# One core, attention and a mixture of experts: another order of ScalarE, VectorE, GpSimd, stores and row buffers in the attention loop, and the routing's steps dealt over four tiles of the shared expert in place of six

## The diff under test

The hunks that are left out give one semaphore in place of two (`zeroed` for `trash_zeroed` and `filled`, `consts2` for `iotas_ready`) and adapt an address check.

- Stores and fills: 4 fills, not 8, are issued before the attention loop, the other nine of the first half in tiles 1 to 9 and the second half from tile 12 on, not 11. The values of each batch are put in place by four transfers at a time, one batch before the loop and one in each of tiles 1 to 3. The store of the layernormed tile and the next load of `x` change places at the start.
- ScalarE: in an attention tile the conversion of the expert weights and the guess for the next layernorm stand ahead of the write of the queries, and the high part of the second layernorm stands behind the copy of the turned output. GpSimd and VectorE are ordered to match; the moments of a tile are taken one tile earlier.
- In the last six attention tiles (n above LAST_Q, which is 25) the turned probabilities are made and copied in two parts, high and low, and the product with the values starts on the high part.
- Buffers: 12 rows, not 8, have a buffer of their own ahead of the ring of 6; the last expert's weights, which share the space of the four new ones, wait until these are scattered. The broadcast load of the down biases (2304 KB) is issued at shared tile 20, not 16.
- Routing: the steps that stood in shared tiles 0 to 5 stand in tiles 0 to 3.

```diff
@@ -39,7 +39,7 @@
 ROW = D + META
 XROW = 2 * D
 RBUF = ROW + TOPK
-RING, FRONT = 6, 8
+RING, FRONT = 6, 12
 FILLS = 13
 FILL = SLOTS // FILLS
 HI, LO = 0, 1
@@ -176,7 +176,7 @@
         delta_s = pro(B * SK)
         HALF = TB // 2
         FIRST = TB + 1
-        FIRST_FILLS, SECOND_FILLS = 8, 11
+        FIRST_FILLS, SECOND_FILLS = 4, 12
         LAST_Q = TILES - KB - 3
         stat0 = pro(FIRST * 6).rearrange("p (t c) -> p t c", t=FIRST)
         mv0 = pro(FIRST * 2).rearrange("p (t c) -> p t c", t=FIRST)
...
@@ -191,9 +191,12 @@
             return cut(arena, "ffn", words, dt)
 
         NX1, NMETA = 3, 4
-        front_rows = arena[:, FFN0:FFN0 + FRONT * RBUF].rearrange("p (i n) -> p i n", i=FRONT)
+        FRONT_1 = 8
+        FRONT_2 = FRONT - FRONT_1
+        front_rows = arena[:, FFN0:FFN0 + FRONT_1 * RBUF].rearrange("p (i n) -> p i n", i=FRONT_1)
+        more_rows = arena[:, FFN0 - FRONT_2 * RBUF:FFN0].rearrange("p (i n) -> p i n", i=FRONT_2)
         downb = ffn(PLACES * D).rearrange("p (e n) -> p e n", e=PLACES)
-        assert FRONT * RBUF <= PLACES * D
+        assert FRONT_1 * RBUF <= PLACES * D
         RING0 = cuts["ffn"]
         ring_rows = ffn(RING * RBUF).rearrange("p (i n) -> p i n", i=RING)
         ffn(-RING * RBUF % 8)
@@ -210,7 +213,9 @@
 
         def row_buf(n):
 
-            return front_rows[:, n, :] if n < FRONT else ring_rows[:, (n - FRONT) % RING, :]
+            if n < FRONT_1:
+                return front_rows[:, n, :]
+            return more_rows[:, n - FRONT_1, :] if n < FRONT else ring_rows[:, (n - FRONT) % RING, :]
 
         def parts(row):
...
@@ -411,7 +417,12 @@
 
         def load_pair(eng, n):
 
-            bufs = front_rows[:, n:n + 2, 0:D] if n < FRONT else ring_rows[:, n - FRONT:n - FRONT + 2, 0:D]
+            if n < FRONT_1:
+                bufs = front_rows[:, n:n + 2, 0:D]
+            elif n < FRONT:
+                bufs = more_rows[:, n - FRONT_1:n - FRONT_1 + 2, 0:D]
+            else:
+                bufs = ring_rows[:, n - FRONT:n - FRONT + 2, 0:D]
             eng.dma_start(bufs, xrows[n:n + 2, :, D:XROW].rearrange("t p n -> p t n")).then_inc(pair_loaded[n // 2], 16)
 
         def reload_row(eng, n):
...
@@ -497,27 +508,25 @@
                     r = slice(j * DK, (j + 1) * DK)
                     for h in range(2):
                         sp.dma_start(kblk[r, h, :, :, j * SK:(j + 1) * SK], k_parts[r, h]).then_inc(kblk_ready, 16)
-                def place_values(u):
-                    sp.wait_ge(v_split, u + 1)
-                    for b in range(2 * u, 2 * u + 2):
-                        src = slice(b % 2 * SK, (b % 2 + 1) * SK)
-                        for j in range(2):
-                            r, c = slice(j * SK, (j + 1) * SK), slice(j * DK, (j + 1) * DK)
-                            for h in range(2):
-                                sp.dma_start(vblk[r, h, b, :, c], v_parts[src, h, u, :, c]).then_inc(vblk_ready, 16)
-
-                for f in range(FIRST_FILLS // 2):
+                def place_values(b):
+                    sp.wait_ge(v_split, b // 2 + 1)
+                    src = slice(b % 2 * SK, (b % 2 + 1) * SK)
+                    for j in range(2):
+                        r, c = slice(j * SK, (j + 1) * SK), slice(j * DK, (j + 1) * DK)
+                        for h in range(2):
+                            sp.dma_start(vblk[r, h, b, :, c], v_parts[src, h, b // 2, :, c]).then_inc(vblk_ready, 16)
+
+                for f in range(FIRST_FILLS):
                     fill(f)
                 sp.wait_ge(ln1_done, TB + 1)
                 sp.dma_start(xin[:, 0, :], x[TB + 2]).then_inc(xin_loaded[0], 16)
                 place_values(0)
-                for f in range(FIRST_FILLS // 2, FIRST_FILLS):
-                    fill(f)
+                sp.wait_ge(xlo_done, TB + 1)
+                store_x(sp, TB)
                 sp.wait_ge(ln1_done, TB + 2)
                 sp.dma_start(xin[:, 1, :], x[TB + 3]).then_inc(xin_loaded[1], 16)
-                for m in range(TB, TB + 2):
-                    sp.wait_ge(xlo_done, m + 1)
-                    store_x(sp, m)
+                sp.wait_ge(xlo_done, TB + 2)
+                store_x(sp, TB + 1)
                 for m in range(TB, TB + 2):
                     turn_x(sp, m)
...
@@ -531,7 +540,7 @@
                         for k in range(2):
                             sp.wait_ge(xrow_stored[k], 16 * 2)
                         load_pair(sp, 0)
-                    if m < TILES:
+                    if 1 <= n and m < TILES:
                         sp.wait_ge(xlo_done, m + 1)
                         store_x(sp, m)
                     if n + 1 < TILES:
@@ -540,7 +549,12 @@
                         sp.wait_ge(wst_split, n)
                         sp.dma_start(wstage[:, (n + 1) % 2, :], early_source(n + 1)
                                      ).then_inc(wstage_loaded[(n + 1) % 2], 16)
-                    if m + 2 < TILES:
+                    if n == 0:
+                        sp.wait_ge(ln1_done, m + 1)
+                        sp.dma_start(xin[:, m % 2, :], x[m + 2]).then_inc(xin_loaded[m % 2], 16)
+                        sp.wait_ge(xlo_done, m + 1)
+                        store_x(sp, m)
+                    if 1 <= n and m + 2 < TILES:
                         sp.wait_ge(ln1_done, m + 1)
                         sp.dma_start(xin[:, m % 2, :], x[m + 2]).then_inc(xin_loaded[m % 2], 16)
                     if m < TILES:
...
@@ -556,16 +570,15 @@
                         sp.wait_ge(nlo_done, n)
                         sp.dma_start(xrows[n - 1], xrow[:, (n - 1) % 2, :]).then_inc(xrow_stored[(n - 1) % 2], 16)
                     if n == TILES - 1:
-                        sp.wait_ge(filled, 16 * 2 * FILLS)
-                        sp.wait_ge(trash_zeroed, 32)
+                        sp.wait_ge(zeroed, 16 * (2 * FILLS + 2))
                         for k in range(2):
                             sp.dma_start(x1_rows[:, k, :], xrows[k, :, 0:D]).then_inc(x1_loaded[k], 16)
                             sp.dma_start(estage[:, k, :], late_source(k)).then_inc(estage_loaded[k], 16)
                         load_pair(sp, 2)
-                    if n == 1:
-                        place_values(1)
-                    if 2 <= n < 2 + FILLS - FIRST_FILLS:
-                        fill(FIRST_FILLS + n - 2)
+                    if 1 <= n < B:
+                        place_values(n)
+                    if 1 <= n < 1 + FILLS - FIRST_FILLS:
+                        fill(FIRST_FILLS + n - 1)
                     elif SECOND_FILLS <= n < SECOND_FILLS + FILLS:
                         fill(FILLS + n - SECOND_FILLS)
...
@@ -577,6 +590,8 @@
                     if n % 2 == 0 and m < FRONT + RING:
                         for k in range(2):
                             sp.wait_ge(xrow_stored[k], 16 * (m // 2 + 1))
+                        if m == FRONT_1:
+                            sp.wait_ge(gate_done, TILES)
                         load_pair(sp, m)
                     if n + 2 < TILES:
                         sp.wait_ge(y_done, n)
@@ -591,7 +606,7 @@
                             sp.dma_start(estage[:, c % 2, :], late_source(c + 2)).then_inc(estage_loaded[c % 2], 16)
                     sp.wait_ge(y_done, n + 1)
                     sp.dma_start(out[n * P:(n + 1) * P, :], yout[:, n % 2, :]).then_inc(y_stored[n % 2], 16)
-                    if n == 2 * FRONT:
+                    if n == 20:
 
                         sp.wait_ge(front_scattered, 32 * FRONT)
                         sp.wait_ge(turned, FRONT)
...
@@ -753,8 +768,8 @@
                     if n == 0:
                         act.wait_ge(kblk_ready, 16 * 8)
                         act.wait_ge(w_split, 3)
-                    if n == KB:
-                        act.wait_ge(vblk_ready, 16 * 16)
+                    if n == TB:
+                        act.wait_ge(vblk_ready, 16 * 4 * B)
                     act.wait_ge(wstage_loaded[n % 2], 16 * (n // 2 + 1))
                     act.activation(early_weights(n, HI), wstage[:, n % 2, :], ACT.Copy, scale=WSCALE)
                     act.activation(wstage[:, n % 2, :], wstage[:, n % 2, :], ACT.Copy, scale=WSCALE).then_inc(wst_hi, 1)
...
@@ -765,7 +780,12 @@
                         gate_out(n - 4)
                     act.wait_ge(pturn_done, n + 1)
                     act.wait_ge(att_done, n)
-                    act.activation(pT, probT_ps, ACT.Copy).then_inc(pT_ready, 1)
+                    if n <= LAST_Q:
+                        act.activation(pT, probT_ps, ACT.Copy).then_inc(pT_ready, 1)
+                    else:
+                        act.activation(pT[:, HI], probT_ps[:, HI], ACT.Copy).then_inc(pT_ready, 1)
+                        act.wait_ge(pturn_lo, n - LAST_Q)
+                        act.activation(pT[:, LO], probT_ps[:, LO], ACT.Copy).then_inc(pT_lo_ready, 1)
                     if n > LAST_Q + 1:
                         n_hi(n - 2)
                     if n == 0:
...
```

(118 more changed lines are left out.)

2 lines of the change are left out of this document (1 added, 1 removed).

## The program it belongs to

```python
def attention(query, ctx, tau, delta):            # B=4, S=1024, D=512, H=16 heads of 32, 64 keys
    q = split_heads(query @ Wq.T + bq); k = split_heads(ctx @ Wk.T + bk); v = split_heads(ctx @ Wv.T + bv)
    scores = (einsum('bhqd,bhkd->bhqk', q, k) * tau[:, None, None, None] + delta[:, None, None, :]) / sqrt(32)
    return merge_heads(softmax(scores) @ v) @ Wo.T + bo

def ffn(x):                                       # 8 experts, top 2, hidden width 512, and a shared expert
    shared = silu(x @ sh_up_w + sh_up_b) @ sh_down_w + sh_down_b
    scores = softmax(x @ gate_w.T)
    topk_w, topk_i = top_k(scores, 2); topk_w = topk_w / (topk_w.sum(-1) + 1e-20)
    comb = sum(one_hot(topk_i, 8) * topk_w)       # (tokens, experts)
    ye = silu(x @ up_w[e] + up_b[e]) @ down_w[e] + down_b[e]
    return sum_e(comb[:, e] * ye[e]) + shared

x = x + attention(layernorm(x), ctx_1024, condB_tau, fside)
x = x + ffn(layernorm(x))
```

## Where the time went without the edit

| | us |
|---|---|
| median of 3 runs | 1022.38 |
| the profiled execution, its own time | 1022.18 |
| its span | 1020.5 |
| PE busy | 940.0 (92%) |
| DVE busy | 585.0 (57%) |
| ACT busy | 520.7 (51%) |
| POOL busy | 485.2 (48%) |

### Profiler output for the unedited kernel

How to read it: one execution, slowest core, us unless ns; L and a number is a source line. 1 busy time by engine, 2 the same in 40 slices (tenths; PEclk the granted TensorE clock), 3 DMA queues, 4 the chain that set the end, 5 groups by cost and what they waited for, 6 DMA issues and landing times.

```text
span 1020.5 us, 22864 instructions
## 1 busy us (share of the span) xinstructions
PE 940.0 (92%) x8250; PEld 619.0 (61%) x8250; DVE 585.0 (57%) x1071; ACT 520.7 (51%) x931; POOL 485.2 (48%) x413
## 2 busy tenths in 40 slices
PE   4979999999999768999979999999999999999994
PEld 3435555555556445666757776767666666767672
DVE  5879898989877765775545543333333333333332
ACT  4667888888888765634434532323232332323230
POOL 6467777777776553257845103323232323323232
PEclk9989999999999998999989999999999999999998
DMA  9688998899986446479998657667666666666653
GB/s 318 194 237 226 278 284 198 260 271 295 267 248 167 124 135 197 156 259 349 373 380 268 232 127 108 105 106 100 114 97 107 102 100 107 104 107 103 110 77 50
DMA packets 233008, 189.85 MB, mean 186 GB/s; under 512 B 169795, under 2 KB 170310, under 8 KB 232774
## 3 DMA queue, kind: packets, MB, share of 16 engines
q1 hardware_dynamic: 213424, 144.56, 51.2%
q0 software_dynamic: 17792, 42.74, 22.0%
q10 hardware_dynamic: 1686, 1.09, 0.4%
HBM read 61.30 MB, written 91.40 MB: 150 GB/s over the span
## 4 chain that ended last, share of the span: by engine, by line
PE 64%; DVE 12%; ACT 9%; DMA 8%; issue 3%; POOL 2%; SPq 1%; DVEq 0%; ACTq 0%; POOLq 0%
PE psum L457 56%; DMA arena<-in_ffn_w 4%; ACT arena L768 3%; PE psum L449 3%; PE psum L1441 2%; PE psum L1599 1%; DMA arena<-in_wqT 1%; DVE arena L1180 1%; ACT arena L790 1%; DMA out<-arena 1%; PE psum L1444 1%; DVE small L1183 1%; DVE arena L1371 1%; ACT arena L648 1%; DVE psum L1193 1%
## 5 line engine op out<-in xcount | busy, mean ns | idle before, releaser
L457 PE MATMUL psum<-arena 128*128 128x256 f16 (+3 forms) x5496 | 764.8, 300 | 20.0 <-ACT arena L740 11.0
L457 PEld LDWEIGHTS psum<-arena 128*128 128x128 f16 (+1 forms) x5496 | 473.2, 98 | 281.9 <-issue 15.9
L1013 POOL DMA_INDIRECT out<-arena x78 | 121.0, 1551 | 323.5 <-DVE arena L1427 323.2
L862 ACT ACTIVATE arena<-arena 128x512 f32 x78 | 56.2, 722 | 172.0 <-DVE arena L1427 172.0
L1409 DVE CAST arena<-arena 128x512 f16<-128x512 f32 x78 | 33.3, 427 | 163.2 <-ACT arena L847 163.2
L847 ACT ACTIVATE arena<-psum,small 128x256 f32<-128x256 f32 x156 | 65.4, 470 | 114.3 <-PE psum L457 114.3
L1427 DVE SCALAR_TENSOR_TENSOR arena<-psum,arena 128x512 f32<-128x512 f32 x78 | 58.6, 751 | 95.6 <-PE psum L457 93.8
L449 PE MATMUL psum<-small,arena 128*128 128x128 f16 x1104 | 78.2, 219 | 5.4 <-POOL arena L881 2.3
L886 POOL TENSOR_TENSOR arena<-arena 128x1024 f16<-128x1024 f32 x32 | 68.0, 2126 | 25.9 <-ACT arena L667 25.9
L992 POOL DMA_INDIRECT sorted_rows<-arena x64 | 66.0, 1031 | 18.6 <-issue 9.7
L449 PEld LDWEIGHTS psum<-small,arena 128*128 128x128 f16 x1104 | 63.9, 98 | 17.2 <-issue 9.1
(11 more groups left out here) (156 smaller groups left out, 985.5 us busy)
## 6 DMA issues: line engine op xcount, KB each, us to landing
sorted_rows<-arena SPq DMA_DIRECT2D x26, 804.0 KB, 5.3
arena<-in_ffn_w SPq DMA_DIRECT2D x72, 256.0 KB, 4.1
xrows<-arena SPq DMA_DIRECT2D x32, 512.0 KB, 3.0
arena<-in_x SPq DMA_DIRECT2D x56, 256.0 KB, 4.3
arena<-xrows SPq DMA_DIRECT2D x32, 256.0 KB, 6.2
out<-arena SPq DMA_DIRECT2D x32, 256.0 KB, 5.2
x_parts<-arena SPq DMA_DIRECT2D x24, 256.0 KB, 3.3
arena<-xrows POOLq DMA_DIRECT2D x18, 256.0 KB, 6.5
```

The source lines that it names most:

```text
L457: last = eng.matmul(dst, lhs(a, k), rhs(c, k), start=(n == 0), stop=(n == 3 * KB - 1))
L862: act.activation(wbias[:, u, :], downb[:, bass.ds(place, 1), :].rearrange("p o n -> p (o n)"), ACT.Copy, scale=slot_meta[:, n % NMETA, u, ...
L1013: pool.indirect_dma_start(out=out[:, :], out_offset=bass.IndirectOffsetOnAxis(ap=slot_meta[:, n % NMETA, u, 0:1].bitcast(U32), axis=0), in ...
```

## Expected

PE, busy 92% of the span, was taken as the bound, so only its idle or low-clock time could go. Opening 6, steady tiles 7, last six tiles 2 and shared expert nothing net sum to 15 us: 1007 us, range 999 to 1016.

## Timing with the edit

Change in run time: +1.2%.

The changed kernel takes 1034.76 us (median of 4 runs, 1033.5 to 1038.72) against 1023.36 us before (4 runs). The ratio is 1.0119, with a 95% interval of 1.0092 to 1.0146: slower by 1.2%, where 1.5% faster was forecast. The profiled execution took 1035.91 us, with a span of 1034.2 us.

A forecast was written before the change was run, and what follows sets the result against it.

The forecast's parts named there:

- nothing net: Shared expert's stage: VectorE's lag from pressed routing set against earlier scatters and the moved bias load; counted as no gain.
- VectorE now waits for one load of x more in tile 0, so I count 6 us: Attention loop's opening: wait, gap and slow matmuls worth 9.3 us, lowered to 6 us for VectorE's extra load wait.
- The gap itself: Opening: PE stands still 5.47 us just before 68 us, read as a load of x queued behind four fills.
- The wait of 1.34 us for the values' transfers: Opening: PE's wait, part of the 9.3 us; the value transfers ahead of the loop are halved.
- fills in the DMA queues: Part of the strongest slower case: fills fill the DMA queues in tiles 1 to 9, helping give back the opening's gain.
- PE's own work bounds the tile: Steady attention tiles: once the wait for ScalarE's copy is gone, PE's work is the limit; 7 us counted.
- the step ahead of it: Steady tiles: weight conversion fills ScalarE's idle time, so its copy comes earlier; PE waited 10.6 us for it.
- The last six tiles: Last six attention tiles: copy of 1.78 us and product of 0.91 us overlap in halves by about 0.4 us, 2 us in all.
- earlier scatters and a later load of the biases: Shared expert: scatters start about 8 us earlier; bias load leaves where ScalarE starved and PE lost 6.24 us.
- VectorE falls behind PE by some 5 us: Shared expert, tiles 1 and 2: some 40 routing steps of about 0.44 us are pressed into fewer tiles.
- The last of these waits: Shared expert: PE's 6.24 us loss where ScalarE starved; the bias load moves away from that place.
- The strongest way to slower: Fills fill DMA queues, dense routing costs 7 us, later bias load stalls ScalarE: 1028 us; slower's chance 0.04.

## Looking back

### Why the prediction was wrong

The forecast was 1007 us, 15 us faster, from 6 us at the opening of the attention loop, 7 us in its steady tiles, 2 us in its last six tiles, and nothing net in the shared expert's stage. The measured time is 1034.76 us, 11.4 us slower than before. The main cause is one move inside the opening, which the forecast passed over: the high and low parts of blocks TB + 2 and TB + 3 of x (TB is 8) are made in attention tile 1, no longer in tile 0 (this is called the split below), and the first of them holds up the queue from which SyncE issues transfers. With this alone put back the kernel takes 1023.97 us, 10.8 us less, the same as before the change. The second is the denser routing: with this alone put back it takes 1029.38 us, 5.4 us less. With both put back it takes 1020.40 us, and the interval of its ratio to the kernel before, 0.9936 to 0.9993, lies under 1.

**"VectorE now waits for one load of x more in tile 0, so I count 6 us" is the step that failed.** The forecast counted 9.3 us for a wait, a gap and slow matmuls at the opening, and took 3 off for that load. PE's gap of 5.47 us went, and tile 1 is reached 7.3 us earlier. But what came to matter was the next load of x, in tile 1. GpSimd made the low part of TB + 2 behind that of query block 7, and so behind PE's projection of it, at 79.8 to 81.0 us. SyncE issues in program order and stood at the store of that block from 64.7 to 81.0 us. The load of x behind it was issued at 85.91 us, VectorE waited 7.34 us for it, and PE 8.26 us for VectorE. With the split put back SyncE issues that load at 71.87 us, and VectorE has no wait for a load before 100 us. The granted clock from 85 to 106 us was 0.76, against 0.98 with the split put back, so in part of that stretch, behind the idle time, PE was at the lower of its levels, 1.2 and not 2.4 GHz; the 12 matmuls behind the wait took 4.49 us where 2.75 is normal. Tiles 1 and 2 took 17.6 and 19.6 us, where they had taken 11.1 and 10.3, and tile 6 began 12.0 us late. The diff shows the move, and the chain from it to the load could be read in the code: what was priced was the load's place, not what SyncE must first wait for.

**The gap itself was misread too.** The forecast took it for a load of x behind four fills. VectorE waited only 1.16 us for such a load. It was ScalarE that stood, in the kernel before, until a store had landed; SyncE had issued two stores at 61.24 us behind the fills, and the buffer of the first is the one that the high part of TB + 2 (L648) is written to. The copy of the turned output (L790), on which PE's product at 70.22 us hangs, stood behind that in ScalarE's order. SyncE's rows and then ScalarE's:

```profile
61.24 2.54 SPq L423 DMA_DIRECT2D x_parts<-arena  x2
```

```profile
68.16 0.63 ACT L648 ACTIVATE arena<-arena 128x512 f16<-128x512 f32 x1 [5.42 <-DMA x_parts<-arena]
...
69.12 1.00 ACT L790 ACTIVATE arena<-psum 128x1024 f16<-128x1024 f16 x1
```

The change took the fills away from ahead of the stores and put the copy ahead of that high part. With the split back in tile 0, but behind the copy, the gap stays away (tile 1 at 69.65 us, against 75.29 before); which of the two did it no run isolates.

**The queue of SyncE.** The wait of 1.34 us for the values' transfers ahead of the loop is gone, but four of them in each of tiles 1 to 3 hold SyncE for 2.7 to 3.5 us a tile, and the forecast put that at nothing. With the split put back the opening is, in the main for this reason, still no faster than before: tile 6 starts at 128.50 us, against 128.02. With the transfers of two batches left out (their values are then missing), on top of the split and the routing put back, tile 6 starts at 123.15 us, and the kernel takes 1016.27 us against 1020.40; PE's wait of 2.00 us in tile 4 becomes 0.24. The forecast named fills in the DMA queues as the danger. The fills were in all these runs; 32 KB transfers in the issuing queue were what cost time.

**The steady tiles: "PE's own work bounds the tile" failed, the step ahead of it held.** ScalarE's copy did come earlier, and PE's wait for it fell from 10.6 to 2.5 us. But VectorE was next in line, not PE. An undisturbed tile takes 10.13 us, in which VectorE has no pause of over 0.2 us, against 10.42 before on average, of which PE worked about 9.9 (it was busy for 48.4 of 51 us). From tile 6 to tile 18 the kernel with the split put back takes 123.55 us, against 125.01 before: 1.5 us in twelve tiles, and 2.8 us in the twenty tiles up to tile 26. What was gained is one wait of VectorE, 0.60 us a tile for ScalarE's guess of the root, which the earlier moments took away. A part of it is lost again: the scaling of the second layernorm takes 0.99 us where it took 0.55, as GpSimd's moved weight split now runs beside it, and that of the first takes 0.64 us where it took 0.78. 10.42 less 0.60 and plus these 0.31 us is 10.13, an estimate from these rows that meets the measured tile. Moving GpSimd's weight split back gave 1019.75 us in place of 1020.40, no difference, as the other scaling met GpSimd instead.

**The last six tiles.** The mechanism was right and its size too, 0.4 us a tile: 9.36 us between two products against 9.79. In sum it brought nothing, 49.0 us for five tiles against 48.9: these tiles ran at a granted clock of 0.90, against 0.97 before. With other parts of the change put back, and the halves in place, the same five tiles took from 47.5 to 52.4 us, so 2 us is less than they vary by. That the halves caused the lower clock is not shown.

**The shared expert's stage**, in which the forecast let two things cancel: the routing steps pressed into four tiles, against earlier scatters and a later load of the biases. "VectorE falls behind PE by some 5 us" was right: PE waits 5.84 us for it, and the 60 matmuls behind take 7.58 us, not 5.43. Nothing net was right as well: from the routing's first product to the first slot it is 188.2 us, against 187.8. But what balances it isn't the earlier scatters. PE's waits for ScalarE's copies of the turned rows fell from 11.0 to 5.7 us in this stage, and they are as low, 5.0 us, with the routing put back. So the row buffers and the place of the bias load are what is left to explain them; these two were not tried apart. The last of these waits was forecast to go and only shrank, from 6.24 to 5.21 us. With the routing dealt over six tiles again, so that the scatters start late, the same stretch takes 181.3 us, and 184.2 us in the run with both put back. So the early scatters weren't needed, and the dense routing was a plain loss.

**The strongest way to slower**, 1028 us, named the dense routing, the fills and the bias load. Added to 1007 us, the terms that it gives (7 us, the opening's 6 us and a stall of 6.24 us as before) make 1026 us. The first was a real term, 5.4 us; the larger one was not among them.

The Trainium skill, "PSUM — Partial Sum Buffer", section "Engine vs sequencer instructions", says that the queues of ScalarE, VectorE and GpSimd are strict FIFO. The trace agrees: GpSimd made the low part of TB + 2 only after that of query block 7, at 79.82 us, though its high part was there at 74.7 us and GpSimd stood idle for 1.33 us before 78.71; and VectorE did nothing from 82.37 to 89.72 us though PE's last scores for it were there at 80.0 us.

### What to carry to other kernels

When an instruction moves by one tile on an engine that works in order, follow its semaphore into every other queue, the issuing engine's above all, and ask what stands behind the wait there; a store that waits in SyncE's queue delays all later loads. When a wait of the bounding engine is taken away, price the gain by the next engine in line and by its own work in that stage, with what will newly run beside it. Test the parts of a bundle one by one: here two parts cost 14 us together and hid that the rest gains some 3 us. And before a gap is priced, find which engine it hangs on and what that engine stands at.

### What the runs showed of the hardware

A VectorE scaling of 128x512 float32 in SBUF takes 0.55 us with GpSimd idle and about 1 us when a GpSimd instruction of 1.16 us is under way. With the parts of TB + 2 and TB + 3 and the routing put back and GpSimd's weight split late again, VectorE's and then GpSimd's timeline:

```profile
210.40 1.03 DVE L1082 TENSOR_SCALAR arena<-arena,small 128x512 f32<-128x512 f32 x1
...
219.34 0.55 DVE L1226 TENSOR_SCALAR arena<-arena,small 128x512 f32<-128x512 f32 x1
```

```profile
209.99 1.16 POOL L917 TENSOR_TENSOR arena<-arena 128x512 f16<-128x512 f32 x1 [1.08 <-ACT arena L676]
```

The slow one ends 0.28 us after GpSimd's instruction. In the run with the weight split early, two such scalings end 0.30 and 0.29 us after GpSimd's, at 216.03 and 217.32 us. So the other's end sets the end of the scaling. The Trainium skill, "SBUF — State Buffer", section "Who interferes with whom", says that such an instruction in its two-port mode and a GpSimd instruction take the shared pair of ports in turn, and that the later one blocks for the whole of the first. The trace agrees in that the scaling never ends before the other in these three pairs; that 0.28 us is less than the 0.55 us it takes alone is not explained here.

Transfers issued one behind the other by SyncE's queue hold it for 0.5 to 1.2 us each in this stretch, four value transfers for 2.7 to 3.5 us, and a turning one for about 1.3 us. By these rows a tile of 10 us has room for about ten to twelve, which is an estimate.
